# Mixture-of-experts kernel: the last output tiles of an expert issued between the next expert's first products, and the preparation work of the boundary spread out differently

## The chip, the cores and the metric

The program runs on one core of one Trainium2 chip. The time is device microseconds of one execution. A second figure, the span, is what the hardware profiler covers of one execution.

## The reference

A gated block: causal cross-attention with 16 heads over (16, 256, 512) tokens, and then a feed-forward layer in which each of 8 experts picks its own 1024 of the 4096 tokens. Cut to the part that the change touches:

```
scores = jax.nn.softmax(xt @ Wr, axis=-1)
G, idx = jax.lax.top_k(scores.T, k)            # k = 1024 tokens for each of 8 experts
X_in = xt[idx]
h = jax.nn.gelu(jnp.einsum('ekd,edh->ekh', X_in, W1) + b1[:, None, :], approximate=False)
X_e = jnp.einsum('ekh,ehd->ekd', h, W2) + b2[:, None, :]
contrib = (G[..., None] * X_e).reshape(E * k, D)
out = jnp.zeros((N, D), dtype=x.dtype).at[idx.reshape(-1)].add(contrib)
```

Here D is 512 and the hidden width is 2048.

## The kernel before, in words

The program has three phases: attention, a selection of tokens for each expert, and the experts. Only the expert phase changes. It is written without a scheduler: each engine has its own program, one instruction stream in the order of the code, and the streams meet only at semaphores. TensorE, VectorE and ScalarE are called PE, DVE and ACT below, GpSimd is POOL, and SP issues the loads of weights.

Every fp32 matrix operand is split in two parts, `hi` (rounded, written by ACT) and `lo` (the rest, written by DVE), and every product is three matmuls: hi·hi, hi·lo, lo·hi. Each matmul here is 128x128 by 512 columns.

An expert `e` takes its 1024 tokens as two halves of 512 and its work has two parts.

- **First half**, `PAIRS` = 8 steps `p`. One step computes two blocks of 128 hidden units for both halves of the tokens by a seven-product scheme (Strassen-Winograd): `product(e, p, at)` for `at` 0 to 6, six matmuls each, into three PSUM banks Q0, Q1, Q2. Between and after them DVE forms sums (`sum_of(n, at, p)`, `at` 1 to 5, line 1549), and ACT keeps the first product (`keep_first`, L1324) and applies Gelu (`gelu_first` L1333, `gelu_sum` L1340). Product 3 waits for `keep_first`; product 4 waits for sum 1; product 5 waits for sum 2, since both use bank Q1; product 2 of the next pair waits for sum 5 of this one. The weights of pair `p+1` are prepared meanwhile: `w1_high` on ACT, `w1_sum` and `w1_low` on DVE. From pair 1 on, PE also works off layer 2 for the pair before (`layer2_tiles`, L1723), 24 matmuls a pair, and these stand between products 4, 5 and 6 and after 6.
- **Second half**, steps `r` = 0 to 17. Layer 2 for the second 512 tokens: one step of 12 matmuls each, with `h_high`, `w2_high` (ACT) and `h_low`, `w2_low` (DVE) three steps ahead at most (`RING` = 3). In the same steps the inputs of the next expert are made ready: the rows gathered by POOL (`gather`) are turned on PE (`turn_tokens`, L1687), copied (`x_copy`), summed (`x_sum`, L1478) and split (`x_high` L1282, `x_low` L1456). It ends with `layer2_end`, the last two layer-2 steps tile by tile for the four tiles of 128 tokens, 6 matmuls a tile, into banks Q0 to Q3, which are also the banks of the next expert's products. `y_scale` (ACT, L1351) empties a bank times the gate, `y_add` (DVE, L1557) adds the bias, and POOL scatters the rows to the output with an add.

Products 0, 1 and 2 of a new expert wait for `y_scale` of tile 0, 1 and 2.

Finding the next expert's tokens is a third strand. DVE writes one-hot tiles (`find_tokens`, `slot`, L1571), PE multiplies them (`place_tokens`, L1773), and `found_tokens` turns the result into row numbers.

The functions that the change touches, and what calls them:

Of the kernel before, what the change touches and what calls it, by code (L numbers as in the profile page):

```python
# [14 lines left out]
P = 128  # L15
# [1090 lines left out]
def expert_phase(nc, a, out, rows_dram, ident, tanh_g, raw1, raw2, w1_in, w2_in, index, b1, numbers, psum, sb_all,  # L1106
# [7 lines left out]
    with ctx:  # L1114
# [63 lines left out]
        def experts(eng, expert):  # L1178

            for e in range(EXPERTS):  # L1180
                expert(e, e == LAST_E)

        @block.sync
        def _(sp):
            def expert(e, last):
                for p in range(PAIRS):
                    if p + 2 < PAIRS or not last:
                        sp.wait_ge(w1_ready, PAIRS * e + p + 1)
                        sp.sem_inc(passed)
                        load_pair(sp, a, raw1, w1_in, e + (p + 2) // PAIRS, (p + 2) % PAIRS)  # L1190
                    for s in (2 * p, 2 * p + 1):
                        sp.wait_ge(w2_ready, STEPS * e + s + 1)
                        sp.sem_inc(passed)
                        load_rows(sp, a, raw2, w2_in, e, s + 2)
                    if p == 3:
                        sp.wait_ge(y_out, 8 * e + 8)
                        sp.sem_inc(passed)
                        sp.dma_start(b2[:], a["L0_ffn_b2"][e].partition_broadcast(P)).then_inc(b2_in, 16)
                for s in range(HB, STEPS):
                    if s + 2 < STEPS or not last:  # L1200
                        sp.wait_ge(w2_ready, STEPS * e + s + 1)
                        sp.sem_inc(passed)
                        load_rows(sp, a, raw2, w2_in, e + (s + 2) // STEPS, (s + 2) % STEPS)

            experts(sp, expert)

        @block.gpsimd
        def _(pool):
# [33 lines left out]
            def expert(e, last):  # L1242
                if not last:
# [15 lines left out]
        def _(act):  # L1259
# [106 lines left out]
            x_high(0, T4, 1, 0)  # L1366

            def expert(e, last):
                for p in range(PAIRS):
                    n = PAIRS * e + p  # L1370
                    keep_first(n)
                    if p + 1 < PAIRS:
                        w1_high(e, p + 1, 0)
                    w2_high(e, 2 * p)
                    if p + 1 < PAIRS:
                        w1_high(e, p + 1, 1)
                    gelu_first(e, p)
                    h_high(e, 2 * p)
                    gelu_sum(e, p, 3, h_second[:, 2 * p + 1], 2 * p + 1)
                    gelu_sum(e, p, 4, h_first[1][:], 2 * p + 1)  # L1380
                    h_high(e, 2 * p + 1)
                    w2_high(e, 2 * p + 1)
                    gelu_sum(e, p, 5, h_second[:, 2 * p], 2 * p)
                for r in range(HB + 2):
# [6 lines left out]
                    if last:  # L1391
                        continue
                    if r in (5, 6):
                        x_copy(e + 1, 0, 2 * (r - 5))
                        x_copy(e + 1, 0, 2 * (r - 5) + 1)
                    if r == 7:
# [3 lines left out]
                    if r == 9:  # L1400
                        w1_high(e + 1, 0, 0)
                    if r == 10:
                        w1_high(e + 1, 0, 1)
                    if r in (11, 12):
                        x_copy(e + 1, 1, 2 * (r - 11))
                        x_copy(e + 1, 1, 2 * (r - 11) + 1)
                    if r == 13:
                        x_high(e + 1, B22, 1, 1)
                    if r == 14:
                        x_high(e + 1, T1, 0, 0)  # L1410
                    if r == 15:
                        x_high(e + 1, T2, 1, 1)
                    if r == 16:
                        x_high(e + 1, T3, 0, 1)
                        x_high(e + 1, T4, 1, 0)
                for t in range(STILES):
                    y_scale(e, 1, t)
# [4 lines left out]
        def _(dve):  # L1422
# [177 lines left out]
            x_low(0, T4, 1, 0)  # L1600

            def expert(e, last):
                for p in range(PAIRS):
                    n = PAIRS * e + p
                    if p + 1 < PAIRS:
                        w1_sum(e, p + 1)
                    sum_of(n, 1, p)
                    if p + 1 < PAIRS:
                        w1_low(e, p + 1, 0)
                    w2_low(e, 2 * p)  # L1610
                    sum_of(n, 2, p)
                    sum_of(n, 3, p)
                    h_low(e, 2 * p)
                    if p + 1 < PAIRS:
                        w1_low(e, p + 1, 1)
                    sum_of(n, 4, p)
                    if p == 0:
                        gates_second(e)
                    if not last and p < 4:
                        find_tokens(e, 2 * p)  # L1620
                        find_tokens(e, 2 * p + 1)
                    if not last and p == 5:
                        found_tokens(e)
                    sum_of(n, 5, p)
                    h_low(e, 2 * p + 1)
                    w2_low(e, 2 * p + 1)
                for r in range(HB + 2):
# [16 lines left out]
                    if r == 10:  # L1644
                        w1_low(e + 1, 0, 0)
                    if r == 11:
                        w1_low(e + 1, 0, 1)
                    if r == 12:
                        x_sum(e + 1, T1)
# [179 lines left out]
```

## Time and profile before

| what | value |
|---|---|
| median of 3 runs | 2326.79 us (2323.38 to 2331.29) |
| the profiled execution | 2326.45 us |
| its span | 2324.7 us |
| mean granted TensorE clock | 0.96 |
| PE busy | 2180.0 us, 94% of the span |
| DVE busy | 1416.1 us, 61% |
| ACT busy | 1246.9 us, 54% |

Busy time of PE is modelled: a matmul's record is longer than the distance to the next one's start, so the starts are what tells how fast PE goes. "Idle" in square brackets at the end of a row is the time in which the engine had nothing running before this instruction, and the arrow names what ended it.

### The profile page before, as it was taken

What the parts mean: (1) busy time and instruction counts of PE and PEld (TensorE: products, weight loads), DVE (VectorE), ACT (ScalarE), POOL (GpSimd) and SP (SyncE); (2) the same over time, 40 slices, a digit from 0 to 9 for tenths busy, and PEclk for the clock granted to TensorE, in tenths of its full rate; (3) what the DMA queues carried; (4) which work ended last, traced back from release to release, by engine and by line L of the source; (5) the groups of instructions that cost most, each with busy time, mean ns of one, the idle gap of its engine ahead of it and who ended that gap; (6) DMA issues with size and microseconds to landing.
All of it is one profiled execution on the core that took longest, in us unless ns stands there. A gap on an engine that the chain in (4) does not pass through costs nothing.

```text
span 2324.7 us, 38693 instructions
## 1 busy us (share of the span) xinstructions
PE 2180.0 (94%) x12247; PEld 1885.5 (81%) x12247; DVE 1416.1 (61%) x3437; ACT 1246.9 (54%) x2349; POOL 428.6 (18%) x375
## 2 busy tenths in 40 slices
PE   6999999999999961899999999999999999999997
PEld 5999999999999860688788788788788788788886
DVE  3455554555445447765865866866757757757654
ACT  3666655655556620545555546546546546546543
POOL 2122322222332121002102102102102102102102
PEclk8999999999999965899999999999999999999999
DMA  4344434344434311134324324324334334334314
GB/s 153 96 135 120 117 113 114 111 132 113 116 100 119 99 68 47 46 96 114 94 88 118 96 88 118 95 92 114 91 96 122 78 96 123 78 96 123 96 46 99
DMA packets 147696, 235.75 MB, mean 101 GB/s; under 512 B 21312, under 2 KB 54224, under 8 KB 147536
## 3 DMA queue, kind: packets, MB, share of 16 engines
q1 hardware_dynamic: 132880, 199.50, 29.1%
q0 software_dynamic: 14656, 34.37, 7.4%
q8 instruction: 69, 1.13, 0.2%
q14 instruction: 91, 0.75, 0.1%
HBM read 149.77 MB, written 33.69 MB: 79 GB/s over the span
## 4 chain that ended last, share of the span: by engine, by line
PE 54%; DVE 2%; issue 1%; ACT 1%; DMA 0%; POOL 0%; DVEq 0%; ACTq 0%; SPq 0%; POOLq 0%
PE bank L1723 28%; PE bank L1713 25%; PE bank L1687 1%; DVE h_second L1549 0%; DMA w_raw<-in_L_ffn_W 0%; DVE h_lo L1525 0%; DVE w_lo L1517 0%; DVE xs L1478 0%; ACT h_hi L1317 0%; PE bank L1773 0%; DVE h_first L1549 0%; ACT h_first L1340 0%; POOL out_x L1232 0%; DVE slot L1571 0%; DVE w_lo L1510 0%
## 5 line engine op out<-in xcount | busy, mean ns | idle before, releaser
L1723 PE MATMUL bank<-w_hi,h_hi 128*128 128x512 f32 x1024 | 401.4, 392 | 3.0 <-DVE w_lo L1517 2.8
L1723 PE MATMUL bank<-w_hi,h_lo 128*128 128x512 f32 x1024 | 398.7, 389 | 0.0
L1723 PE MATMUL bank<-w_lo,h_hi 128*128 128x512 f32 x1024 | 398.5, 389 | 0.0
L1713 PE MATMUL bank<-x_hi,w_hi 128*128 128x512 f32 x896 | 355.8, 397 | 21.0 <-DVE h_second L1549 14.1
L1713 PE MATMUL bank<-x_hi,w_lo 128*128 128x512 f32 x896 | 350.2, 391 | 0.0
L1713 PE MATMUL bank<-x_lo,w_hi 128*128 128x512 f32 x896 | 350.1, 391 | 0.0
L499 DVE CUSTOM_DVE_ANT_0 E<-bank,mask 128x128 f32<-128x128 f32 (+1 forms) x512 | 162.7, 355 | 232.2 <-PE bank L658 229.9
L473 ACT ACTIVATE ET<-bank 128x384 f32<-128x384 f32 x256 | 124.5, 486 | 210.2 <-PE bank L667 209.9
L1723 PEld LDWEIGHTS bank<-w_hi,h_hi 128*128 128x128 f32 x1024 | 192.3, 188 | 44.6 <-DVE h_lo L1525 4.1
L1723 PEld LDWEIGHTS bank<-w_hi,h_lo 128*128 128x128 f32 x1024 | 192.2, 188 | 40.1
L1723 PEld LDWEIGHTS bank<-w_lo,h_hi 128*128 128x128 f32 x1024 | 192.4, 188 | 38.8
L1713 PEld LDWEIGHTS bank<-x_hi,w_hi 128*128 128x128 f32 x896 | 169.0, 189 | 64.9 <-DVE h_second L1549 13.4
L1713 PEld LDWEIGHTS bank<-x_hi,w_lo 128*128 128x128 f32 x896 | 169.0, 189 | 36.0
L1713 PEld LDWEIGHTS bank<-x_lo,w_hi 128*128 128x128 f32 x896 | 169.2, 189 | 33.6
L1517 DVE TENSOR_TENSOR w_lo<-w_raw,w_hi 128x512 fp32r<-128x512 f32 x256 | 175.4, 685 | 20.1 <-ACT w_hi L1306 20.0
L1232 POOL DMA_INDIRECT out_x<-y,picks_out x64 | 132.4, 2069 | 258.8 <-DVE y L1557 237.4
L1213 POOL COPY picks_in<-index 128x4 uint32<-128x4 uint32 x16 | 5.6, 352 | 911.5 <-DVE index L1582 541.4
L1306 ACT ACTIVATE w_hi<-w_raw 128x512 fp32r<-128x512 f32 x256 | 158.6, 619 | 21.5 <-DMA w_raw<-in_L_ffn_W 20.8
L1340 ACT ACTIVATE h_second<-h_second,b 128x512 f32<-128x512 f32 x128 | 92.8, 725 | 128.9 <-DVE h_second L1549 128.7
L667 PE MATMUL bank<-ident,E 128*128 128x128 f32 x768 | 134.4, 285 | 16.6 <-ACT E L418 16.5
L1525 DVE TENSOR_TENSOR h_lo<-h_second,h_hi 128x512 fp32r<-128x512 f32 x128 | 88.5, 692 | 98.6 <-ACT h_hi L1317 96.4
L1317 ACT ACTIVATE h_hi<-h_second 128x512 fp32r<-128x512 f32 x128 | 81.0, 633 | 113.9 <-issue 98.7
(232 smaller groups left out, 4768.0 us busy)
## 6 DMA issues: line engine op xcount, KB each, us to landing
w_raw<-in_L_ffn_W SPq DMA_DIRECT2D x256, 256.0 KB, 2.7
w_raw<-in_L_ffn_W SPq DMA_DIRECT2D x64, 512.0 KB, 3.8
K_stacked<-KT_hi SPq DMA_DIRECT2D x256, 64.0 KB, 2.2
Q_stacked<-QT_hi SPq DMA_DIRECT2D x256, 64.0 KB, 2.0
token_rows<-rows SPq DMA_DIRECT2D x16, 520.0 KB, 3.2
xin<-in_x SPq DMA_DIRECT2D x16, 512.0 KB, 3.8
cin<-in_ctx SPq DMA_DIRECT2D x16, 512.0 KB, 4.7
K_stacked<-KT_lo SPq DMA_DIRECT2D x128, 64.0 KB, 2.0
```

What stands on the lines that cost most here:

```text
L473: act.activation(ET[n % 2][:], PT[n % 2][:, 0:3 * P], ACT.Copy).then_inc(et_done, 1)
L499: ins = dve.tensor_tensor_reduce(out=E[e][:, lo:hi], in0=S[e][:, lo:hi], in1=mask[:, (1 - t) * P:2 * P], scale=-SCALE, scalar=-MASKED, op0 ...
L667: ins = pe.transpose(PT[n % 2][:, k * P:(k + 1) * P], E[n % 2][:, k * P:(k + 1) * P], ident[:])
L1232: pool.indirect_dma_start(out=out_rows, out_offset=bass.IndirectOffsetOnAxis(ap=picks_out[th][:, t:t + 1], axis=0), in_=y[:, t, :], in_off ...
L1306: act.activation(w2_hi[s % RING][:], raw2[s % 2][:], ACT.Copy).then_inc(w2_hi_done, 1)
L1317: act.activation(h_hi[s % RING][:], src[:] if s < HB else src, ACT.Copy).then_inc(h_hi_done, 1)
L1340: act.activation(tile, tile, ACT.Gelu, bias=b1[:, bass.ds(e, 1), m]).then_inc(h_done, 1)
L1517: dve.tensor_tensor(w2_lo[s % RING][:], raw2[s % 2][:], w2_hi[s % RING][:].bitcast(F32), ALU.subtract).then_inc(w2_ready, 1)
L1525: dve.tensor_tensor(h_lo[s % RING][:], src, h_hi[s % RING][:].bitcast(F32), ALU.subtract).then_inc(h_ready, 1)
L1687: ins = pe.transpose(R[k][:, t * P:(t + 1) * P], (spare if first_rows else xg)[:, t, k * P:(k + 1) * P], ident[:])
L1713: ins = pe.matmul(ACC[at][:, :], l[:, k, :], r[:, x, k, :], start=(at in OPEN and i == 0), stop=(i == 5), skip_group_check=True)
L1723: return pe.matmul((R, Q)[th][t][:, :], x[s % RING][:, cols], w[s % RING][:, :], start=(m == 0 and n == 0), stop=(m == HB - 1 and n == 2))
```

## The change

`layer2_end` is no longer one block at the end of an expert. In the first pair of the next expert PE now issues: tiles 0 and 1 of `layer2_end`, product 0, tile 2, products 1 to 4, tile 3, products 5 and 6. ACT's `y_scale` calls for those tiles move to the places between, and `y_add` moves to pairs 1 (two tiles), 2 and 3. The last expert keeps the old end.

The weights of pair 1 are now prepared in the second half of the expert before, like those of pair 0, and earlier in it (`w1_sum` at `r` 0 and 5 in place of 7). The copies and sums of the second token half move up by one step (`turn_tokens` at `r` 9 and 10 in place of 10 and 11), and the last `x_high` and `x_low` (T3, T4) no longer share one step. `find_tokens` and `place_tokens` each start one pair later, `gates_second` moves from pair 0 to pair 4, and the bias load waits at pair 5 in place of 3. For the first expert, pair 1's weights are prepared ahead of its first product's sums.

PE, the first half:

```diff
+            def first_half(e, f):
                 for p in range(PAIRS):
                     before, after = 2 * p - 2, 2 * p - 1
-                    product(e, p, 0)
-                    product(e, p, 1)
-                    product(e, p, 2)
-                    if not last and 1 <= p <= 4:
-                        place_tokens(e, 2 * p - 2)
-                        place_tokens(e, 2 * p - 1)
-                    product(e, p, 3)
-                    product(e, p, 4)
+                    if p == 0 and e is not None:
+                        layer2_end(e, (0, 1))
+                    product(f, p, 0)
+                    if p == 0 and e is not None:
+                        layer2_end(e, (2,))
+                    product(f, p, 1)
+                    product(f, p, 2)
+                    if f < LAST_E and 2 <= p <= 5:
+                        place_tokens(f, 2 * p - 4)
+                        place_tokens(f, 2 * p - 3)
+                    product(f, p, 3)
+                    product(f, p, 4)
+                    if p == 0 and e is not None:
+                        layer2_end(e, (3,))
...
-                    if not last and r in (10, 11):
-                        turn_tokens(e + 1, 1, 2 * (r - 10))
-                        turn_tokens(e + 1, 1, 2 * (r - 10) + 1)
-                layer2_end(e)
+                    if not last and r in (9, 10):
+                        turn_tokens(e + 1, 1, 2 * (r - 9))
+                        turn_tokens(e + 1, 1, 2 * (r - 9) + 1)
+                if last:
+                    layer2_end(e, (0, 1, 2, 3))
```

DVE, the second half and the first:

```diff
+                    if e is not None and 0 < p < 4:
+                        if p == 1:
+                            y_add(e, 1, 0)
+                        y_add(e, 1, p)
+                    if p == 4:
+                        gates_second(f)
...
+                    if r == 0:
+                        w1_sum(e + 1, 0)
+                    if r in (1, 2):
+                        w1_low(e + 1, 0, r - 1)
                     if r == 5:
                         gates_of(e + 1, 0)
-                    if r == 7:
-                        w1_sum(e + 1, 0)
+                        w1_sum(e + 1, 1)
+                    if r in (6, 7):
+                        w1_low(e + 1, 1, r - 6)
...
                     if r == 13:
-                        gates_of(e + 1, 1)
-                        x_sum(e + 1, T3)
                         x_low(e + 1, B22, 1, 1)
+                        x_sum(e + 1, T2)
                     if r == 14:
-                        x_sum(e + 1, T2)
+                        x_low(e + 1, T1, 0, 0)
```

ACT at the boundary between two experts, before: `y` rows are `y_scale` of the four tiles, `first_product` is `keep_first`, `h_first0<-bank0` is `gelu_first`, and `x3` counts like instructions in a row.

```order
L1282 ACTIVATE x_hi<-xs 128x1024 x3
L1351 ACTIVATE y<-bank0,gate1 128x512
L1351 ACTIVATE y<-bank1,gate1 128x512
L1351 ACTIVATE y<-bank2,gate1 128x512
L1351 ACTIVATE y<-bank3,gate1 128x512
L1324 ACTIVATE first_product<-bank0 128x512
L1293 ACTIVATE w1_hi1<-w1_raw1 128x512
L1295 ACTIVATE w1_hi1<-w1_raw1 128x256
L1306 ACTIVATE w2_hi0<-w2_raw0 128x512
L1299 ACTIVATE w1_hi1<-w_sums 128x1024
L1333 ACTIVATE h_first0<-bank0,b1 128x512
L1317 ACTIVATE h_hi0<-h_first0 128x512
```

The same place in the changed program:

```order
L1292 ACTIVATE x_hi<-xs 128x1024 x2
L1361 ACTIVATE y<-bank0,gate1 128x512
L1361 ACTIVATE y<-bank1,gate1 128x512
L1334 ACTIVATE first_product<-bank0 128x512
L1361 ACTIVATE y<-bank2,gate1 128x512
L1343 ACTIVATE h_first0<-bank0,b1 128x512
L1361 ACTIVATE y<-bank3,gate1 128x512
L1316 ACTIVATE w2_hi0<-w2_raw0 128x512
L1327 ACTIVATE h_hi0<-h_first0 128x512
```

The three weight instructions are gone from pair 0, and the emptying of tile 3 now stands ahead of the first `h_hi` of the new expert.

DVE from sum 4 of pair 0 (`h_first1<-bank1`) to sum 5 (`h_second<-h_second,bank2`), before:

```order
L1549 TENSOR_TENSOR h_first1<-bank1,first_product 128x512
L1450 COPY gate1<-gate_next 128x4
L1563 COPY part_now<-part 128x64
L144 TENSOR_TENSOR column<-iota,part_now 128x256
L148 TENSOR_TENSOR token<-column,tile_no 128x256
L149 TENSOR_SCALAR token<-column,lane 128x256
L1571 TENSOR_TENSOR slot0<-iota,part_now 128x512
L1571 TENSOR_TENSOR slot1<-iota,part_now 128x512
L1549 TENSOR_TENSOR h_second<-h_second,bank2 128x512
```

DVE from sum 4 of pair 0 to sum 1 of pair 1 (`h_second<-first_product,bank1`), in the changed program:

```order
L1582 TENSOR_TENSOR h_first1<-bank1,first_product 128x512
L1582 TENSOR_TENSOR h_second<-h_second,bank2 128x512
L1558 TENSOR_TENSOR h_lo1<-h_first1,h_hi1 128x512
L1550 TENSOR_TENSOR w2_lo1<-w2_raw1,w2_hi1 128x512
L1523 TENSOR_TENSOR w_sums<-w1_raw0 128x256
L1524 TENSOR_TENSOR w_sums<-w1_raw0 128x256
L1527 TENSOR_TENSOR w_sums<-w_sums,w1_raw0 128x256
L1530 TENSOR_TENSOR w_sums<-w_sums,w1_raw0 128x256
L1582 TENSOR_TENSOR h_second<-first_product,bank1 128x512
```

The token search no longer stands between sums 4 and 5 of pair 0. The four `w_sums` still stand ahead of sum 1 of pair 1.

## Rows read from the trace of the kernel before

**Rows 1.** The page, busy time of the engines over the whole span.

```profile
PE 2180.0 (94%) x12247; PEld 1885.5 (81%) x12247; DVE 1416.1 (61%) x3437; ACT 1246.9 (54%) x2349; POOL 428.6 (18%) x375
```

**Rows 2.** Busy time by stretch, expert 4: us; PE, PEld, DVE, ACT, POOL; clock, DMA.

```profile
1632.52:1803.89 171.37, 169.29 (x785) 138.62 (x785) 119.05 (x197) 94.70 (x151) 27.87 (x20) 1.00 0.37 101
```

**Rows 3.** Who PE waited for from 975 us on: us in total, times, longest.

```profile
PE bank L1713 <- DVE h_second L1549: 12.4, 13, 1.0
PE bank L1723 <- DVE w_lo L1517: 2.8, 5, 1.1
```

**Rows 4.** PE in order of time, a boundary: start us, us, instruction, [idle before].

```profile
1454.83 0.39 PE L1723 MATMUL bank<-w_hi,h_lo 128*128 128x512 f32 x1
1455.34 0.47 PE L1723 MATMUL bank<-w_hi,h_hi 128*128 128x512 f32 x1
...
1467.47 0.39 PE L1713 MATMUL bank<-x_hi,w_lo 128*128 128x512 f32 x1
1468.85 0.47 PE L1713 MATMUL bank<-x_hi,w_hi 128*128 128x512 f32 x1 [0.99 <-DVE h_second L1549]
...
1475.47 0.50 PE L1713 MATMUL bank<-x_hi,w_hi 128*128 128x512 f32 x1 [0.90 <-DVE h_second L1549]
...
1478.42 0.40 PE L1713 MATMUL bank<-x_hi,w_lo 128*128 128x512 f32 x1
1478.85 0.50 PE L1713 MATMUL bank<-x_hi,w_hi 128*128 128x512 f32 x1
```

**Rows 5.** DVE in order of time, the same boundary.

```profile
1449.16 0.22 DVE L1441 TENSOR_SCALAR gate_next<-xg,tanh_g 128x4 f32<-128x4 f32 x1
...
1468.01 0.69 DVE L1549 TENSOR_TENSOR h_second<-bank,first_product 128x512 f32<-128x512 f32 x1 [0.78 <-PE bank L1713]
...
1473.53 1.29 DVE L1571 TENSOR_TENSOR slot<-iota,part_now 128x512 bf16<-128x512 bf16 x2
1474.73 0.68 DVE L1549 TENSOR_TENSOR h_second<-h_second,bank 128x512 f32<-128x512 f32 x1
...
1476.53 0.42 DVE L1490 TENSOR_TENSOR w_sums<-w_raw 128x256 f32<-128x256 f32 x1
...
1478.11 0.68 DVE L1549 TENSOR_TENSOR h_second<-first_product,bank 128x512 f32<-128x512 f32 x1
```

**Rows 6.** DVE's groups by shape, 1632 to 1804 us: the bias add.

```profile
L1557 DVE SCALAR_TENSOR_TENSOR y<-b,gate,y 128x512 f32<-128x512 f32 x9 | 6.3, 744 | 0.0
```

**Rows 7.** ACT in order of time, the same boundary as rows 4.

```profile
1457.40 0.68 ACT L1351 ACTIVATE y<-bank,gate 128x512 f32<-128x512 f32 x1
1458.48 0.69 ACT L1351 ACTIVATE y<-bank,gate 128x512 f32<-128x512 f32 x1 [0.41 <-PE bank L1723]
...
1471.99 0.72 ACT L1340 ACTIVATE h_first<-h_first,b 128x512 f32<-128x512 f32 x1 [1.61 <-DVE h_first L1549]
1472.86 0.63 ACT L1317 ACTIVATE h_hi<-h_first 128x512 fp32r<-128x512 f32 x1
1473.39 0.62 ACT L1306 ACTIVATE w_hi<-w_raw 128x512 fp32r<-128x512 f32 x1
1475.53 0.73 ACT L1340 ACTIVATE h_second<-h_second,b 128x512 f32<-128x512 f32 x1 [1.52 <-DVE h_second L1549]
1476.16 0.58 ACT L1324 ACTIVATE first_product<-bank 128x512 f32<-128x512 f32 x1
```

**Rows 8.** POOL and PE in order of time: last gather of a half, its first turn.

```profile
2117.74 0.97 POOL L1219 DMA_INDIRECT xg<-token_rows,picks_in  x1 [0.30 <-issue]
...
2125.75 0.93 PE L1687 MATMUL bank<-ident,xg 128*128 128x128 f32 x7
```

**Rows 9.** DMA issues at 2117.6 to 2117.8 us: kind, count, us to landing.

```profile
xg<-token_rows,picks_in POOLq DMA_INDIRECT x1, 4.5
```

**Rows 10.** PE in order of time, the start of the first expert.

```profile
943.89 0.80 PE L1713 MATMUL bank<-x_hi,w_hi 128*128 128x512 f32 x1 [6.65 <-DVE x_lo L1456]
...
945.34 0.63 PE L1713 MATMUL bank<-x_hi,w_hi 128*128 128x512 f32 x1
```

More of the change, by code:

```diff
@@ L1178, in experts, with first_half @@
         def experts(eng, expert):
-            for e in range(EXPERTS):
-                expert(e, e == LAST_E)
+            expert(None, 0)
+            for e in range(LAST_E):
+                expert(e, e + 1)
+            expert(LAST_E, None)
         @block.sync
         def _(sp):
-            def expert(e, last):
+            def first_half(f):
                 for p in range(PAIRS):
-                    if p + 2 < PAIRS or not last:
-                        sp.wait_ge(w1_ready, PAIRS * e + p + 1)
+                    sp.wait_ge(w1_ready, PAIRS * f + p + 1)
+                    sp.sem_inc(passed)
+                    if p + 2 < PAIRS or f < LAST_E:
+                        load_pair(sp, a, raw1, w1_in, f + (p + 2) // PAIRS, (p + 2) % PAIRS)
+                    for s in (2 * p, 2 * p + 1):
+                        sp.wait_ge(w2_ready, STEPS * f + s + 1)
@@ L1195, in expert @@
[L1195 to L1203, printed above, removed]
+                        sp.dma_start(b2[:], a["L0_ffn_b2"][f].partition_broadcast(P)).then_inc(b2_in, 16)
@@ L1205, in _, with expert @@
+            def expert(e, f):
+                if e is not None:
+                    for s in range(HB, STEPS):
+                        if s + 2 < STEPS or f is not None:
+                            sp.wait_ge(w2_ready, STEPS * e + s + 1)
+                            sp.sem_inc(passed)
+                            load_rows(sp, a, raw2, w2_in, e + (s + 2) // STEPS, (s + 2) % STEPS)
+                if f is not None:
+                    first_half(f)
             experts(sp, expert)
@@ L1240, in _, with expert @@
             gather(0, 1)
-            def expert(e, last):
-                if not last:
+            def expert(e, f):
+                if e is None:
+                    return
+                if f is not None:
                     pool.wait_ge(index_set, e + 1)
@@ L1399, in expert @@
                         x_high(e + 1, B21, 1, 0)
[L1400 to L1406, printed above, removed]
+                    if r in (10, 11):
+                        x_copy(e + 1, 1, 2 * (r - 10))
+                        x_copy(e + 1, 1, 2 * (r - 10) + 1)
+                    if r == 12:
+                        x_high(e + 1, B22, 1, 1)
                     if r == 13:
-                        x_high(e + 1, B22, 1, 1)
+                        x_high(e + 1, T1, 0, 0)
                     if r == 14:
-                        x_high(e + 1, T1, 0, 0)
+                        x_high(e + 1, T2, 1, 1)
                     if r == 15:
-                        x_high(e + 1, T2, 1, 1)
+                        x_high(e + 1, T3, 0, 1)
                     if r == 16:
-                        x_high(e + 1, T3, 0, 1)
                         x_high(e + 1, T4, 1, 0)
-                for t in range(STILES):
-                    y_scale(e, 1, t)
+                if last:
+                    for t in range(STILES):
+                        y_scale(e, 1, t)
+            def expert(e, f):
+                if e is not None:
+                    second_half(e, f is None)
+                if f is not None:
+                    first_half(e, f)
             experts(act, expert)
@@ L1729, in layer2_wait, with layer2_tiles @@
                 pe.wait_ge(w2_ready, STEPS * e + s + 1)
-            def layer2_tiles(e, s, tiles, last=False):
+            def layer2_tiles(e, s, tiles):
                 if 0 in tiles:
@@ L1742, in layer2_tiles @@
                             pe.wait_ge(sums, 5 * PAIRS * (e + 1) + t - 2 + 5)
-                        elif not last:
+                        elif e < LAST_E:
                             pe.wait_ge(found_out, e + 1)
@@ L1750, in layer2_tiles, with layer2_end @@
                     ins.then_inc(step_done, 1)
-            def layer2_end(e):
-                layer2_wait(e, STEPS - 2)
-                layer2_wait(e, STEPS - 1)
-                for t in range(STILES):
+            def layer2_end(e, tiles):
+                if 0 in tiles:
+                    layer2_wait(e, STEPS - 2)
+                    layer2_wait(e, STEPS - 1)
+                for t in tiles:
                     for n in range(3):
```

136 lines of the change are left out of this document (83 added, 53 removed).

## The prediction

> **What bounds the kernel now.** I read the busy shares first [rows 1]: PE leads with 94% of the span, against 61% and 54% for DVE and ACT. Then the stretch of one expert [rows 2]: 171.37 us with PE busy for 169.29 at a granted clock of 1.00, the full 2.4 GHz. So inside an expert there is hardly anything to win except PE's own waits. The list of waits [rows 3] says that from the second pair of the first expert on PE waits 13 times for a DVE sum, 12.4 us in total, and 5 times for a DVE `w_lo`, 2.8 us. 13 is two for each of experts 1 to 6 and one for the last. They all stand near the boundary between experts, and rows 4, 5 and 7 show one such boundary on PE, DVE and ACT.
>
> To measure by starts: from 1455.34 to 1467.47 PE starts 53 further matmuls, 0.227 us apart. Thus 6 matmuls are 1.36 us, 12 are 2.72, 30 are 6.81 and 36 are 8.17. What a start comes later than 0.227 is lost. In [rows 4]:
> - 1454.83 to 1455.34: 0.28 lost ahead of `layer2_end` (the last `w_lo` of the half is late);
> - 1467.47 to 1468.85: 1.38 − 0.23 = 1.15 lost. Product 5 waits for sum 2, which reads bank Q1 after product 4. Nothing stands between the two in pair 0;
> - 1475.47: idle 0.90 plus the 0.16 by which matmul records overlap (0.39 long, 0.227 apart) = 1.06 lost. Product 2 of pair 1 waits for sum 5 of pair 0, and [rows 5] show why: DVE was still at the `slot` tiles of the token search, 1473.53 to 1474.73;
> - 1478.42 to 1478.85: 0.20 lost. Product 4 of pair 1 waits for sum 1, which DVE reaches at 1478.11 after its four `w_sums`.
>
> Sum per boundary: 1.15 + 1.06 + 0.20 = 2.41, plus 0.28.
>
> **The change, step by step.**
>
> *Product 5 against sum 2.* Tile 3 of `layer2_end` now stands between products 4 and 5: 1.36 us of PE work. The wait needed 1.38 from the last start, and the cover gives 0.23 + 1.36 = 1.59. The 1.15 goes. No PE work is added, since the tile is only moved.
>
> *Product 2 against sum 5.* The search is out of pair 0, so sum 5 runs as soon as product 6 is done. That is 0.31 behind PE (1467.70 to 1468.01 in [rows 4, 5]) plus 0.69, and two products (2.72) cover it. The 1.06 goes. In pair 1 DVE gets the search (2.85, from the end of sum 4, which ended just before 1471.99 in [rows 7], to 1474.73) and two bias adds of 0.74 [rows 6]. Sum 5 is then ready at 0.31 + 0.69 + 1.48 + 2.85 + 0.69 + 0.15 = 6.2 after product 5. PE has 36 matmuls, 8.17, until it needs it: hidden with 2 to spare.
>
> *What is late next, at product 0.* It now follows tile 1 and waits for `y_scale` of tile 0. That one is held up on ACT by the last `x_high`, whose place relative to `layer2_end` stays as it is. In [rows 7] it runs 1457.40 to 1458.08 without idle time before it, so product 0 could start 0.15 later (the distance from a sum's end, 1468.70, to the matmul's start, 1468.85) at 1458.23. PE would be there at 1455.34 + 2.72 = 1458.06. **New wait of 0.17.** For product 2, `y_scale` of tile 2 begins 0.42 after the tile (1458.06 to 1458.48), so it is done at 1.11 + 0.15 = 1.26, and product 1 covers 1.36.
>
> *What is late next, in pair 1.* Let 0 be the time at which PE starts product 5 of pair 0. The ACT queue now holds `y_scale` of tile 3 ahead of the new expert's work. It starts at 0.42 and gives way at 1.01; then `w2_hi` to 1.63 and `h_hi` to 2.16 (0.53 from one start to the next [rows 7]). On DVE `h_lo` follows, to about 3.07, and only then sum 4, to 3.67. Gelu 3.79 to 4.51 (0.12 behind a sum: 1471.87 to 1471.99), `h_hi` 4.66 to 5.29 (0.15 behind), `w2_hi` to 5.81, Gelu of sum 5 to 6.44, `keep_first` 6.34 to 6.92. Product 3 of pair 1 can start at 7.07. PE comes there after 30 matmuls, at 6.81. On DVE `w2_lo` ends at 6.72, the four `w_sums` take 1.58 (1476.53 to 1478.11 [rows 5]), to 8.22, and sum 1 to 8.90. Product 4 can start at 8.97, where 36 matmuls end at 8.17. **New wait of 0.8 in all** (0.26 at product 3, the rest at product 4), in place of the 0.20.
>
> *The second half.* At `r` = 13 DVE loses the gate row, 0.22 long and 0.14 from start to start (0.08 overlaps). The rest of steps 13 to 15 is as long as before, so the 0.28 shrinks by 0.14. The weight work at `r` 0 to 7 I cost at nothing: DVE's fullest step is `h_lo`, `w_lo` and `w_sums`, 0.6 + 0.6 + 1.58 = 2.8 us against 2.72 of PE, followed by a lighter one, and the ring is three deep. If that cover is gone, it costs a wait such as the longest of [rows 3], 1.1.
>
> *The gather.* `turn_tokens` of the second token half moves ahead by one step, 2.72. In the expert with the least room the last gather starts at 2117.74 [rows 8] and lands 4.5 later [rows 9], at 2122.24; the turn moves from 2125.75 to 2123.03. It still finds its rows, by 0.8. Costed at nothing.
>
> *The first expert.* It has no tiles to put ahead of product 5, so that 1.15 stays. It gains up to 1.06 + 0.20 and pays for the preparation of pair 1 ahead of its first sum. No row shows that cost; the bounds are nothing and all of the gain. I take 0.8 net, nearer the gain, as its four `w_sums` stood there already.
>
> *The sum.* Experts 1 to 6: (2.41 − 0.17 − 0.80) × 6 = 8.6. Last expert: it had no search and only the first wait, 1.15 − 0.97 = 0.2. Ends of seven halves: 0.14 × 7 = 1.0. First expert 0.8. Together 10.6 from the profiled execution of 2326.45: 2315.9. That execution lies 0.3 below the median of the runs, so the forecast is **2316 us**. A measurement of this kernel can tell some 0.3%, 7 us, from no change.
>
> **A rule of the Trainium skill.** [Rows 2] grant the full clock throughout an expert in which PE waits four times. "TensorE: Matmul & The Clock Gate", section "A second HAM failure mode: psum-queue depth-cycling", holds that frequent short idle spells between groups of matmuls can make the clock go up and down. By that rule fewer waits would bring more than their sum, or new ones cost more; by the rows the clock takes no part, and the sum stands at 10.6. This is weighed as a rival below.
>
> **The rivals.**
> - *The new waits are hidden.* The walks above carry latencies of 0.1 to 0.3 through eight instructions, so both new waits may vanish. The gain is then 10.6 + 0.97 × 7 = 17.4, the time 2309. Against it: `y_scale` of tile 3 really stands ahead of `h_hi`, and `w_sums` ahead of sum 1.
> - *The preparation of two weight pairs crowds the second half.* DVE or ACT fall behind around `r` = 5 to 7, where ACT has two copies and the split of pair 1 in one step, and PE waits for a `w_lo` once per expert. Price from [rows 3]: 1.1 × 7 = 7.7, the gain falls to 2.9, the time is 2323. For it: the 0.28 wait shows that DVE is already at its limit in such steps. Against it: the early steps are light.
> - *The change moves nothing,* because something else holds PE at the same points: 2326.5. The rows name sum 2 and sum 5 as releasers without another near, so I give this little.
> - *Slower: the clock falls at each boundary.* At the first expert PE stood 6.65 us and came back at half clock, 1.2 GHz: the matmul records are 0.63 long in place of 0.39 [rows 10], and the starts double in distance. A slow matmul costs 0.2 more. If the new pattern of short groups and short waits did the same, it decides from 10.6 / 7 = 1.5 us per boundary on, which is seven or eight slow matmuls; with fourteen, taken as an example, the 2.8 each turn the gain of 10.6 into a loss of 9: 2335. Against it: waits of 1.15 and 1.06 did not do it. By the Trainium skill's rule above the clock would do this.
> - *Slower: the turn comes before its rows.* It needs a landing 2.3 us later than the 4.5, since 0.8 are free and 10.6 / 7 = 1.5 must be eaten. Small chance.
>
> **How the numbers follow.** Forecast as worked out (gain 7 to 14): 0.56. New waits hidden: 0.16. Crowded second half: 0.18. Nothing moves: 0.04. Slower by clock or gather: 0.06, of which 0.01 stays within 7 us. Faster by over 0.3%: 0.56 + 0.16 = 0.72; within: 0.18 + 0.04 + 0.01 = 0.23; slower: 0.05. The range reaches from the hidden case, 2309, to the crowded one, 2323.
>
> **What would show it.** In the trace after: no wait of product 5 in experts 1 to 7; no wait of product 2 of pair 1; instead product 0 about 0.2 late behind an ACT `y`, and products 3 and 4 of pair 1 0.3 and 0.5 late, the latter behind sum 1 after `w_sums`; experts of about 170 us in place of 171.4. The clock at 1.00. The forecast is wrong if a new wait on `w_lo`, `h_lo` or `xg` shows in the second half, or if the waits in pair 1 are twice as long or absent.

## The result and the profile after

The changed kernel takes **2319.41 us** (median of 17 runs, 2310.48 to 2325.19) where the kernel before takes 2329.06 us in the same comparison (median of 17, 2323.38 to 2335.5). The ratio is **0.9958, 95% interval 0.9948 to 0.9968**: faster, by 9.7 us between the medians and 9.8 by the ratio. The forecast was 2316, with a range of 2309 to 2323. The profiled execution after took 2316.57 us, 9.9 less than the 2326.45 before.

The page, busy time over the span of 2314.8 us; it answers to [rows 1]:

```profile
PE 2178.1 (94%) x12247; PEld 1883.4 (81%) x12247; DVE 1415.2 (61%) x3437; ACT 1242.4 (54%) x2349; POOL 408.3 (18%) x375
```

The work is the same, and so are the shares. Two whole experts, by stretch, from product 4 of one pair 1 to the next; they answer to [rows 2]:

```profile
1473.29:1643.07 169.78, 169.14 (x784) 138.56 (x785) 119.02 (x197) 94.22 (x152) 24.56 (x20) 1.00 0.38 102
1643.07:1812.68 169.61, 169.10 (x784) 138.65 (x784) 118.86 (x197) 94.28 (x152) 24.16 (x20) 1.00 0.39 101
```

An expert takes 169.7 in place of 171.4, with the granted clock at 1.00 as before. Who PE waited for from 975 us on, in us, times and longest; this answers to [rows 3]:

```profile
PE bank L1779 <- DVE w_lo L1550: 2.6, 6, 0.7
PE bank L1769 <- DVE h_second L1582: 2.4, 7, 0.4
PE bank L1743 <- DMA xg<-token_rows,picks_in: 0.3, 1, 0.3
```

The 13 waits for a sum of 12.4 us have become 7 of 2.4. The waits for a `w_lo` are still there, and one turn waited for gathered rows. Now one boundary on PE, in order of time; it answers to [rows 4]:

```profile
1450.96 0.39 PE L1779 MATMUL bank<-w_hi,h_lo 128*128 128x512 f32 x1
1451.96 0.47 PE L1779 MATMUL bank<-w_hi,h_hi 128*128 128x512 f32 x1 [0.61 <-DVE w_lo L1550]
...
1454.57 0.39 PE L1779 MATMUL bank<-w_hi,h_lo 128*128 128x512 f32 x1
1454.83 0.47 PE L1769 MATMUL bank<-x_hi,w_hi 128*128 128x512 f32 x1
1455.14 0.40 PE L1769 MATMUL bank<-x_lo,w_hi 128*128 128x512 f32 x1
...
1464.44 0.39 PE L1769 MATMUL bank<-x_hi,w_hi 128*128 128x512 f32 x1
...
1471.29 0.50 PE L1769 MATMUL bank<-x_hi,w_hi 128*128 128x512 f32 x1
1471.63 0.39 PE L1769 MATMUL bank<-x_lo,w_hi 128*128 128x512 f32 x1
...
1472.55 0.40 PE L1769 MATMUL bank<-x_hi,w_lo 128*128 128x512 f32 x1
1473.29 0.49 PE L1769 MATMUL bank<-x_hi,w_hi 128*128 128x512 f32 x1 [0.34 <-DVE h_second L1582]
1473.62 0.39 PE L1769 MATMUL bank<-x_lo,w_hi 128*128 128x512 f32 x1
```

By starts (unrounded), with 0.227 for each matmul as before: the end of the half at 1451.96 loses 0.77. Product 0 at 1454.83 is 0.04 late (0.04 to 0.07 at the seven boundaries). Product 5 of pair 0 is at 1464.44, right behind tile 3. Product 2 of pair 1 doesn't wait. Product 3 of pair 1 (1471.29) is 0.04 late and product 4 (1473.29) 0.51 (0.49 to 0.51). And behind each late start the next one follows 0.31 to 0.34 later in place of 0.227, another 0.1 each time.

ACT and DVE at the same place, in order of time, answer to [rows 7] and [rows 5]. ACT:

```profile
1464.75 0.69 ACT L1361 ACTIVATE y<-bank,gate 128x512 f32<-128x512 f32 x1 [2.05 <-PE bank L1779]
1465.34 0.62 ACT L1316 ACTIVATE w_hi<-w_raw 128x512 fp32r<-128x512 f32 x1
1465.86 0.62 ACT L1327 ACTIVATE h_hi<-h_first 128x512 fp32r<-128x512 f32 x1
...
1468.12 0.73 ACT L1350 ACTIVATE h_first<-h_first,b 128x512 f32<-128x512 f32 x1 [1.03 <-DVE h_first L1582]
...
1470.66 0.57 ACT L1334 ACTIVATE first_product<-bank 128x512 f32<-128x512 f32 x1
```

DVE:

```profile
1466.71 0.69 DVE L1558 TENSOR_TENSOR h_lo<-h_first,h_hi 128x512 fp32r<-128x512 f32 x1
1467.32 0.69 DVE L1582 TENSOR_TENSOR h_first<-bank,first_product 128x512 f32<-128x512 f32 x1
...
1470.98 0.42 DVE L1523 TENSOR_TENSOR w_sums<-w_raw 128x256 f32<-128x256 f32 x1
...
1472.21 0.43 DVE L1530 TENSOR_TENSOR w_sums<-w_sums,w_raw 128x256 f32<-128x256 f32 x1
1472.55 0.68 DVE L1582 TENSOR_TENSOR h_second<-first_product,bank 128x512 f32<-128x512 f32 x1
```

The chain is the one that was forecast: `y` of tile 3 holds back `h_hi` (ends 1466.48), `h_lo` holds back sum 4 (1467.32), and through Gelu, `h_lo`, `w_lo` and four `w_sums` sum 1 begins at 1472.55.

To compare many kernels I use the **expert phase**: from the first matmul of product 1 of the first expert (the one behind the wait of [rows 10]) to the last matmul's start. For the changed kernel these are

```profile
945.74 0.80 PE L1769 MATMUL bank<-x_hi,w_hi 128*128 128x512 f32 x1 [6.77 <-DVE x_lo L1489]
...
2301.35 0.39 PE L1779 MATMUL bank<-w_hi,h_lo 128*128 128x512 f32 x1
```

which makes 1355.61 us, against 1367.84 before: 12.2 less. The whole execution gained only 9.9, because the part ahead, whose work the change leaves alone, ended 1.85 later in this execution and the rest lies behind the last matmul. Over the profiles below that start lies anywhere from 941.0 to 954.4. That is why I read small effects in the expert phase, not in one whole execution. The phase is itself read from one execution of each kernel, though, so how much it varies from execution to execution is not known. A hint is the loss at the ends of the halves: it lies between 3.51 and 4.47 in four kernels below whose code there is the same (changed, search back, tile 3 later, sum 1 first). So differences of under 1 us are not read as effects.

### The profile page after: what moved, and what is told of

It is laid out like the page before. It is cut to its first block and busy times, and to the rows that moved or that the text cites. A ratio compares the mean times of both kernels' runs of the same rounds, so it can differ in the third digit from the quotient of the medians.

```text
span 2314.8 us, 38695 instructions
## 1 busy us (share of the span) xinstructions
PE 2178.1 (94%) x12247; PEld 1883.4 (81%) x12247; DVE 1415.2 (61%) x3437; ACT 1242.4 (54%) x2349; POOL 408.3 (18%) x375
## 5 line engine op out<-in xcount | busy, mean ns | idle before, releaser
L1240 POOL DMA_INDIRECT out_x<-y,picks_out x64 | 113.5, 1773 | 538.4 <-DVE y L1590 506.9
L1316 ACT ACTIVATE w_hi<-w_raw 128x512 fp32r<-128x512 f32 x256 | 158.5, 619 | 13.6 <-DMA w_raw<-in_L_ffn_W 13.2
L417 ACT ACTIVATE E<-E,least 128x128 f32<-128x128 f32 x256 | 102.2, 399 | 62.4 <-DVE least L499 58.3
```

What stands on the lines that cost most here:

```text
L417: act.activation(E[e][:, 0:P], E[e][:, 0:P], ACT.Exp, bias=least[e][:, 0:1], scale=-1.0)
L1240: pool.indirect_dma_start(out=out_rows, out_offset=bass.IndirectOffsetOnAxis(ap=picks_out[th][:, t:t + 1], axis=0), in_=y[:, t, :], in_off ...
L1316: act.activation(w2_hi[s % RING][:], raw2[s % 2][:], ACT.Copy).then_inc(w2_hi_done, 1)
```

## The experiments

The last two columns are losses by starts. One gives those over 0.15 in pairs 0 and 1 at each boundary (the first expert is left out), the other the sum over the seven ends of a half, of all over 0.10. Ratios are to the kernel before, in runs beside it; kernels of different rows are compared by these ratios, not by their medians.

| kernel | median us | ratio (95%) | phase us | lost in pairs 0 and 1 of a boundary | ends us |
|---|---|---|---|---|---|
| before | 2329.06 | 1 | 1367.84 | 1.15, 1.06 to 1.10, 0.20 | 4.15 |
| changed | 2319.41 | 0.9958 (0.9948 to 0.9968) | 1355.61 | 0.49 to 0.51 | 3.79 |
| search back | 2324.57 | 0.9983 (0.9964 to 1.0003) | 1363.61 | 1.46, 0.18 to 0.20 | 3.51 |
| search alone | 2321.16 | 0.9959 (0.9940 to 0.9979) | 1358.48 | 1.15 | 3.99 |
| tile 3 later on ACT | 2315.91 | 0.9942 (0.9922 to 0.9963) | 1349.90 | none | 3.66 |
| sum 1 first on DVE | 2316.22 | 0.9941 (0.9916 to 0.9965) | 1354.49 | 0.28 to 0.33 | 4.47 |
| `x_low` one step later | 2312.93 | 0.9933 (0.9913 to 0.9953) | 1352.52 | 0.49 to 0.51 | 1.84 |
| both | **2304.34** | **0.9896 (0.9878 to 0.9914)** | 1347.81 | none | 2.56 |
| no interleaving | 2318.99 | 0.9972 (0.9953 to 0.9991) | 1356.18 | 1.15 | 2.88 |
| four row buffers | 2316.67 | 0.9947 (0.9928 to 0.9965) | 1353.05 | 0.51 | 1.10 |
| both, four buffers | 2307.14 | 0.9905 (0.9884 to 0.9926) | 1344.73 | none | none over 0.10 |

**The search back in pair 0,** in the changed kernel:

```diff
-                    if f < LAST_E and 1 <= p <= 4:
-                        find_tokens(f, 2 * p - 2)
-                        find_tokens(f, 2 * p - 1)
+                    if f < LAST_E and p < 4:
+                        find_tokens(f, 2 * p)
+                        find_tokens(f, 2 * p + 1)
...
-                    if f < LAST_E and 2 <= p <= 5:
-                        place_tokens(f, 2 * p - 4)
-                        place_tokens(f, 2 * p - 3)
+                    if f < LAST_E and 1 <= p <= 4:
+                        place_tokens(f, 2 * p - 2)
+                        place_tokens(f, 2 * p - 1)
```

The first part is on DVE, the second on PE.

> The changed kernel with the token search put back one pair: its first part stands between sums 4 and 5 of pair 0 again. Queue theory: sum 5 comes 2.75 us later on DVE, at 7.0 after the start of product 5; product 2 of pair 1 waits 1.7 us, product 4 starts at 10.5 in place of 8.96, of which 0.2 is the matmuls of the search. That is 1.35 us more per boundary for six experts and 1.1 in the first, 9 us in all: the time goes back nearly to that of before (0.3% to 0.5% above the changed kernel). Rival, cover theory: the 5.4 us of layer-2 work that now stand in pair 0 would have hidden the search anyway; then this run equals the changed kernel within 1 us.

Measured: phase 1363.61, 8.0 more than the changed kernel, and 2324.57 us (ratio 0.9983). Of the 8.0, 0.8 are gathered rows that come late at two places, which the move of the search does not explain by itself. PE's waits for a sum rise from 2.4 to 8.2:

```profile
PE bank L1769 <- DVE h_second L1582: 8.2, 7, 1.3
```

Six of the seven waits are those of product 2 of pair 1, 1.46 by starts; at the last boundary, where no search stands, product 4 loses 0.51 as in the changed kernel. It was DVE's queue, the search ahead of sum 5, that made it. The other reading, that the new order of PE alone covers it, falls.

**The search move alone,** in the kernel before (the `find_tokens` and `found_tokens` calls on DVE and `place_tokens` on PE one pair later, nothing else):

> The kernel before with nothing but the token search one pair later (find_tokens in pairs 1 to 4, place_tokens in 2 to 5, found_tokens in 6). Queue theory: sum 5 of pair 0 ends at 3.8 after the start of product 5, sum 1 of pair 1 at 8.2, so the waits of 1.06 and 0.20 and the two slow restarts of 0.1 behind them go, 1.4 us for six experts and 1.1 in the first: 9.5 us less than before, a ratio of 0.996, the same as the whole change. The wait of product 5, 1.15, stays in all experts. Rival: the gain needs the interleaved tiles; then this run gives 3 us or less.

Measured: phase 1358.48, 9.4 less than before, and 2321.16 us. The second wait of each boundary is gone, the first stays:

```profile
PE bank L1713 <- DVE h_second L1549: 6.9, 7, 1.0
```

So this one edit, which in the changed kernel hardly shows beside the rest, brings 9.4 of the 12.2 us of the phase. As whole times its ratio of 0.9959 is not to be told from that of the full change.

**Tile 3 later on ACT,** in the changed kernel:

```diff
                     if p == 0:
-                        if e is not None:
-                            y_scale(e, 1, 3)
                         w2_high(f, 0)
...
                     gelu_first(f, p)
+                    if p == 1 and e is not None:
+                        y_scale(e, 1, 3)
```

> The changed kernel with y_scale of tile 3 moved on ACT from ahead of the first h_hi of pair 0 to behind gelu_first of pair 1. Queue theory with ACT as the cause: h_hi, h_lo and sum 4 come 1.3 us earlier, sum 1 of pair 1 ends at 7.6 after the start of product 5 in place of 8.9, and products 3 and 4 no longer wait: 0.8 us less at each of seven boundaries, 5.5 us below the changed kernel (ratio to before 0.9935). Rival, DVE as the cause: the four w_sums ahead of sum 1 decide; then 1 us or less is won here.

Measured: phase 1349.90, 5.7 less than the changed kernel. No wait for a sum is left from 975 us on; these two rows are the whole list:

```profile
PE bank L1779 <- DVE w_lo L1550: 2.4, 5, 1.0
PE bank L1743 <- DMA xg<-token_rows,picks_in: 0.3, 1, 0.3
```

On ACT the emptying of tile 3 now fills time behind Gelu in pair 1:

```profile
1470.50 0.69 ACT L1343 ACTIVATE h_first<-bank,b 128x512 f32<-128x512 f32 x1 [0.29 <-PE bank L1769]
1471.09 0.68 ACT L1361 ACTIVATE y<-bank,gate 128x512 f32<-128x512 f32 x1
```

The wait at product 4 began at this `y`, at the head of the whole walk of the forecast.

**Sum 1 ahead of `w_sums` on DVE,** in the changed kernel's pair 1:

```diff
-                    if 0 < p < PAIRS - 1:
+                    if 1 < p < PAIRS - 1:
                         w1_sum(f, p + 1)
                     sum_of(n, 1, p)
+                    if p == 1:
+                        w1_sum(f, p + 1)
```

> The changed kernel with sum 1 of pair 1 put ahead of the four w_sums on DVE. Both queues lead to the same matmul: sum 1 would end at 7.7 after the start of product 5, behind keep_first, so only the small wait of product 3 (0.15) is left: 0.6 us less at each of seven boundaries, 4.4 us below the changed kernel (ratio to before 0.994). If ACT alone were the cause, nothing would be won here. A late w_sums could make product 0 of pair 2 wait instead; it has 6 us to spare.

Measured: phase 1354.49, only 1.1 less. Product 4 doesn't wait, but product 5 of the same pair now does, 0.28 to 0.33 each time, since sum 2 stands behind the `w_sums` and the `w_lo` that have slid down. DVE in order of time:

```profile
1473.78 0.69 DVE L1582 TENSOR_TENSOR h_second<-first_product,bank 128x512 f32<-128x512 f32 x1 [0.31 <-issue]
1474.39 0.42 DVE L1523 TENSOR_TENSOR w_sums<-w_raw 128x256 f32<-128x256 f32 x1
...
1477.51 0.68 DVE L1582 TENSOR_TENSOR h_second<-bank,first_product 128x512 f32<-128x512 f32 x1
```

and PE, which starts product 5 at 1478.24, 0.51 behind the last matmul:

```profile
1477.73 0.39 PE L1781 MATMUL bank<-w_hi,h_lo 128*128 128x512 f32 x1
1478.24 0.50 PE L1771 MATMUL bank<-x_hi,w_hi 128*128 128x512 f32 x1
```

The ends also lost 0.7 more in this profile. My expectation missed the wait of product 5, and the phase is only 1.1 less for the 4.4 expected. The whole times don't decide it: the ratio of 0.9941 is the 0.994 expected, but its interval holds that of the changed kernel too. What the trace shows is that a swap within a full queue passes the wait on, while taking work out of the full stretch, as in the experiment ahead of this, ends it.

**`x_low` of T1 one step later,** from `r` = 14 to 15, in the changed kernel:

```diff
-                    if r == 14:
-                        x_low(e + 1, T1, 0, 0)
                     if r == 15:
                         x_sum(e + 1, T4)
+                        x_low(e + 1, T1, 0, 0)
```

> The changed kernel with the x_low of operand T1 moved on DVE from step r = 14 to r = 15, behind the last w_lo of the half. Backlog theory: the waits ahead of layer2_end (0.22 to 0.84, 3.8 us in seven halves) come from DVE's queue in steps 13 to 15; 1.14 us less ahead of the last h_lo and w_lo takes all of them away: 3.5 us below the changed kernel. Rival, load theory: the last row loads of W2 land late beside the scatter; then the waits of 0.8 stay and at most 1 us is won. Counter-cost: the last x_low ends 1.1 later, still 5 us ahead of product 4 and 5, and y_scale of tile 0 is not touched.

Measured: phase 1352.52, 3.1 less. The seven losses at the ends, 3.79 in all, have become four of 0.29, 1.06, 0.39 and 0.11, 1.84 together; another 0.4 of the 3.1 is the wait for gathered rows, which isn't there in this execution. So DVE's full steps were part of the cause. The 1.06 that is left at one boundary follows an ACT that stood 1.29 for a row of W2:

```profile
1439.56 0.63 ACT L1316 ACTIVATE w_hi<-w_raw 128x512 fp32r<-128x512 f32 x1 [1.29 <-DMA w_raw<-in_L_ffn_W]
```

**Both edits together:**

> Both mends in one kernel: y_scale of tile 3 in pair 1 and x_low of T1 behind the last w_lo. The two waits stand at different places, so the gains should add: 5.5 + 3.5 = 9 us below the changed kernel, ratio to before 0.992. If the load theory holds, 6 us and 0.9935.

Measured: 2304.34 us, ratio 0.9896 (0.9878 to 0.9914), the shortest median of all. Phase 1347.81, 7.8 less than the changed kernel where 9 were expected; five waits for `w_lo` stay, 1.8 us.

**The interleaving taken out,** the rest of the change kept: the four tiles of `layer2_end` in one block, and all four `y_scale` ahead of `keep_first`.

```diff
                     if p == 0 and e is not None:
-                        layer2_end(e, (0, 1))
+                        layer2_end(e, (0, 1, 2, 3))
                     product(f, p, 0)
-                    if p == 0 and e is not None:
-                        layer2_end(e, (2,))
...
```

> The changed kernel with layer2_end in one block ahead of the first product again, and the four y_scale ahead of keep_first; the search, the weight pairs and the token sums stay where the change put them. Queue theory: product 5 waits 1.15 again at seven boundaries, with its slow restart of 0.1, but tile 3 is emptied long before the first h_hi, so the waits of products 0, 3 and 4 (0.86 together) go: 0.4 x 7 = 2.7 us above the changed kernel, as fast as the search move alone. Rival: if the interleaving carries the gain, this run is 7 us or more above the changed kernel.

Measured: phase 1356.18, 0.6 more than the changed kernel where 2.7 were expected. The ratio, 0.9972 for 0.9958, would make it 3, with intervals that overlap. Product 5 waits again at every boundary, and product 4 of pair 1 no longer does:

```profile
1465.42 0.47 PE L1765 MATMUL bank<-x_hi,w_hi 128*128 128x512 f32 x1 [0.99 <-DVE h_second L1578]
```

So the interleaving, as it stood in the change, took away 1.23 per boundary (1.15 and 0.08 for the restart behind it) and gave back most of it: 0.89 in pairs 0 and 1 (0.04, 0.04 and 0.51, and 0.30 for the three restarts). The ends of halves lost 3.79 in all with it and 2.88 without; no run shows whether that is its doing. With tile 3 moved on ACT it is worth 1356.18 − 1349.90 = 6.3. Between the search alone (1358.48) and this kernel lie another 2.3 us, which belong to the rest of the change, the weights and sums prepared elsewhere; 1.1 of them are at the ends of halves (3.99 and 2.88).

**Four buffers for rows of W2,** in the changed kernel, in place of two. Every `s % 2` of `raw2` and `w2_in` becomes `s % 4`, and SP asks for row `s + 4` once row `s` is split:

```diff
-                        load_rows(sp, a, raw2, w2_in, f, s + 2)
+                        load_rows(sp, a, raw2, w2_in, f, s + 4)
...
```

> The changed kernel with four buffers for the raw rows of W2 in place of two, so that each row is asked for two steps (5.4 us) earlier; the order of all work stays. Load theory of the waits at the ends of the seven halves (3.8 us in the changed kernel): the rows that land late hold ACT back for a step, and DVE, which has no room there, passes it on to PE. ACT's waits for W2 rows, 13 us over the expert phase, should then go nearly to nothing, and of the 3.8 about 2 should go (what is left is the share of DVE's own backlog, since moving x_low alone took 2.1): expert phase 1353.6 in place of 1355.6, time about 2317. Backlog theory alone: ACT's waits go, PE's waits at the ends of the halves stay at 3.8, phase 1355.6, time 2319. The waits of 0.5 at product 4 of pair 1 stay in both.

Measured: phase 1353.05, 2.6 less, 2316.67 us. The row of ACT's waits for W2, 13.2 us in the changed kernel,

```profile
ACT w_hi L1316 <- DMA w_raw<-in_L_ffn_W: 13.2, 20, 2.7
```

has no counterpart any more, and PE has only one entry left from 975 us on, product 4's:

```profile
PE bank L1771 <- DVE h_second L1584: 2.4, 7, 0.4
```

The ends lose 0.15 to 0.19 each, 1.10 in place of 3.79. In the changed kernel one can follow a late row through the engines. ACT first, then DVE (what it waits for is that `w_hi`, and from there to the `w_lo` that PE needs it has no idle time):

```profile
1444.53 0.63 ACT L1316 ACTIVATE w_hi<-w_raw 128x512 fp32r<-128x512 f32 x1 [0.60 <-DMA w_raw<-in_L_ffn_W]
```

```profile
1445.30 0.69 DVE L1550 TENSOR_TENSOR w_lo<-w_raw,w_hi 128x512 fp32r<-128x512 f32 x1 [0.54 <-ACT w_hi L1316]
1445.91 1.22 DVE L1489 TENSOR_TENSOR x_lo<-xs,x_hi 128x1024 fp32r<-128x1024 f32 x1
1447.05 1.22 DVE L1511 TENSOR_TENSOR xs<-xs 128x1024 f32<-128x1024 f32 x1
...
1451.12 0.69 DVE L1550 TENSOR_TENSOR w_lo<-w_raw,w_hi 128x512 fp32r<-128x512 f32 x1
```

With four buffers the same boundary passes with 0.18 lost:

```profile
1452.02 0.39 PE L1781 MATMUL bank<-w_hi,h_lo 128*128 128x512 f32 x1
1452.43 0.47 PE L1781 MATMUL bank<-w_hi,h_hi 128*128 128x512 f32 x1
```

**All three together:**

> The best kernel so far (tile 3 emptied in pair 1, x_low of T1 one step later) with four buffers for the raw rows of W2 in place of two. Load theory: of the 2.5 us lost at the ends of halves there (five waits on w_lo) at least 2 go, expert phase 1345.5 in place of 1347.8, time about 2302. Backlog theory alone: the five waits stay, 1347.8 and 2304. If the loads, now two steps ahead, fall on the gathers and scatters instead, waits for xg show up and the time is above 2306.

Measured: phase 1344.73, the shortest, with one entry in the list of waits from 975 us on:

```profile
PE bank L1744 <- DMA xg<-token_rows,picks_in: 0.4, 1, 0.4
```

The late rows account for the ends here too. The expectation also named a sign of harm: waits for `xg` and a time above 2306. Both are there, but the one wait costs 0.57 by starts, too little to explain the time, and without the four buffers the search-back kernel had a longer one (0.71). The whole time, 2307.14 (six runs, 2302.15 to 2314.28), misses the 2302 and isn't to be told from 2304.34, the intervals overlap. In its profiled execution the part ahead ended at 954.39, 7 us later than in the profile of the two edits (947.36). Whether four buffers have a share in that stays open; four buffers alone had 947.22.

## Why the prediction was right, and where its sizes were off

**Where PE waits.** Right. Both waits are gone, and each by the edit that was named: the 1.06 to 1.10 of product 2 comes back (as 1.46) when the search goes back, and the 1.15 of product 5 comes back when the interleaving is taken out.

**What is late next, in pair 1.** Right: "product 4 can start at 8.97" after product 5; measured 1473.29 − 1464.44 = 8.85 from its first matmul, at each of the seven boundaries. Against the 8.17 of 36 matmuls that is 0.68 for the forecast 0.80: 0.04 at product 3 with 0.11 for the restart behind it, and 0.51 at product 4, where 0.26 and 0.54 were forecast. The whole walk ran 0.11 earlier than forecast from its first step on, as `y` of tile 3 began 0.31 behind product 5's first matmul (1464.75) and not 0.42. And product 3 started 0.06 behind the end of `keep_first` (1471.23) where 0.15 was taken. Taking the `y` of tile 3 out of the walk ends it.

**Product 0.** The time was right, the loss smaller: product 0 starts 1454.83 − 1451.96 = 2.87 behind the first matmul of `layer2_end`, 2.89 forecast (1458.23 − 1455.34). But 0.08 of that is the restart behind the late `w_lo`, which was there before as well. New are the 0.04 to 0.07 ahead of product 0 and its own restart of 0.08.

**Ends of seven halves.** The term that failed: "the 0.28 shrinks by 0.14", 1.0 in all. The seven losses went from 4.15 to 3.79, 0.4 less. I took the 0.28 of one boundary for all, while in the trace of before they run from 0.28 to 1.23, and looked at DVE's load alone. The runs show two causes that meet in the same steps: DVE's full steps (moving one `x_low` took 2.0 of 3.79 in one kernel, 1.1 of 3.66 in another) and rows of W2 that land late (four buffers took 2.7). With the `x_low` moved and four buffers nothing over 0.10 is left. Where rows are never late, DVE's full steps cost 0.15 to 0.19 at an end, so the late rows are the larger part, and the full steps are why they reach PE.

**The boundary as a whole.** The forecast had 1.44 us less in pairs 0 and 1 of each (2.41 − 0.17 − 0.80). Measured by starts, the boundary shown lost 2.41 and three restarts of 0.08 to 0.11, 2.71 together; it now loses 0.59 and again three restarts, 0.89 together, which is 1.82 less. So the restarts, which the forecast left out, cancel, and the 0.38 more is 0.25 at products 3 and 4 and 0.13 at product 0: new waits smaller than forecast. With everything else in an expert, from product 4 to product 4 over experts 1 to 6, it takes 169.89 on average in place of 171.73: 1.84 less, 11.0 for six, where the forecast had 1.44 and 0.14.

**The last expert.** Forecast 0.2 and 0.14 less; measured 0.34 more (170.17 in place of 169.83 from product 4 to product 4). The loss at the end of the half ahead of it rose from 0.43 to 0.84.

**The gather.** Costed at nothing, with 0.8 to spare. The spare was a misread size: the forecast let the last gather stay where it was, 8.01 − 2.72 = 5.3 ahead of its turn. It starts only 4.69 ahead in the changed kernel (here for the turn at 2112.87), since the four gathers now take 4.5 in place of 3.9 from the first start to the last:

```profile
2108.18 0.95 POOL L1227 DMA_INDIRECT xg<-token_rows,picks_in  x1 [0.30 <-issue]
```

Against the 4.5 of a landing that leaves 0.2. At one place, in the first expert, the turn was 0.45 late. A new wait on `xg` in the second half was among the forecast's own signs of being wrong; it came true in this small size:

```profile
1093.87 0.33 PE L1743 MATMUL bank<-ident,xg 128*128 128x128 f32 x1 [0.29 <-DMA xg<-token_rows,picks_in]
```

**The first expert.** Forecast 0.8 net. From the first matmul of the phase to product 4 of pair 1 it took 19.31 before and takes 17.96 now, 1.35 less, more than the upper bound of 1.26. The 0.89 + 0.20 lost at products 2 and 4 of pair 1 are gone with the two restarts behind them, and so is one start at half clock. With the search move alone it is 17.59, so the preparation of pair 1 costs 0.37. It shows as a loss at product 3 of pair 0, 0.51 (0.3 if the last start of half clock is counted at its own 0.43):

```profile
950.60 0.63 PE L1769 MATMUL bank<-x_hi,w_lo 128*128 128x512 f32 x1
951.34 0.49 PE L1769 MATMUL bank<-x_hi,w_hi 128*128 128x512 f32 x1
```

**The sum.** 10.6 forecast; 12.2 in the expert phase (1.35 in the first expert, 11.04 over six, −0.34 ahead of the last, 0.19 behind), 9.9 between the profiled executions, 9.8 by the ratio. The time lies 3.4 above the forecast: 2.3 of it because the kernel before itself had a higher median in this comparison (2329.06 for 2326.79), and most of the rest because the gain was 0.8 to 0.9 smaller. That the sum came so near is in part luck: in this execution the steps of the boundaries gave more than forecast, the ends of the halves less, and the part ahead of the phase, which no step speaks of, took 1.85 back.

**The rivals.** Hidden waits: no, 0.51 and 0.04 are there, and 0.04 to 0.07 at product 0. A crowded second half: no, all six waits for a `w_lo` stand at the ends of halves and none near `r` = 5 to 7. And with the interleaving out and the two weight pairs kept, the ends lose less (2.88) than before (4.15). The clock: the windows of whole experts grant 1.00 after as before, and an expert of the kernel with the search back, with its wait of 1.46, has it too:

```profile
1476.39:1647.40 171.01, 169.45 (x784) 138.56 (x784) 118.51 (x196) 94.36 (x151) 26.60 (x20) 1.00 0.38 101
```

So what "TensorE: Matmul & The Clock Gate" of the Trainium skill, section "A second HAM failure mode: psum-queue depth-cycling", says of short idle spells between groups isn't borne out at a few waits of up to 1.5 us per expert. The half clock shows only behind the long wait at 945.74, as in [rows 10].

**What the prediction didn't see** is whose gain it was. It gave 1.15 of each boundary to the interleaving and 1.06 to the search, and booked the new 0.8 as a common cost. That cost goes when the emptying of tile 3 is moved on ACT or the interleaving is taken out. By the phases the search move brought 9.4 of the 12.2, the other preparation work 2.3 and the interleaving 0.6. The 9.4 is clear; the last two are differences of single executions, and the whole times leave room for up to a few us of interleaving.

## What to carry to other kernels

When several edits come together, book each new wait against the edit that makes it: here one edit of few lines gave three quarters of the gain in the expert phase, and the elaborate one became worth 6 us only when one instruction was moved out of a full stretch. In a queue that is full for a while, moving work out of the stretch helps and a swap inside it passed the wait on. And where losses differ from one repetition to the next (0.28 to 1.23), look for a transfer beside the engine: double buffers that are just enough on average are late in some repetitions, and here two more of them removed the spread.

## What the runs showed of the hardware

At a granted clock of 1.00, after a wait for a semaphore, the first matmul's record is 0.47 to 0.50 long in place of 0.39 and the next one starts 0.30 to 0.34 later in place of 0.227: 0.1 us for each wait, even one of 0.04 (1454.83). A row block of W2 (256 KB) takes 2.7 us from issue to landing at the median from 975 us on:

```profile
w_raw<-in_L_ffn_W SPq DMA_DIRECT2D x250, 256.0 KB, 2.7
```

At 1434 to 1446 us, beside the scatter, the median of three rows is 4.0; that the scatter is the cause is not shown:

```profile
w_raw<-in_L_ffn_W SPq DMA_DIRECT2D x3, 256.0 KB, 4.0
out_x<-y,picks_out POOLq DMA_INDIRECT x3, 5.8
```

With two buffers a row is asked for only when DVE has split the row two before it, so such a delay reaches ACT.
